# Head norms by batch, ScalarE normalizing each head, VectorE working on 512 columns

## What was changed

The statistics chain (tail_a, rs) runs per batch instead of per pair. ScalarE normalizes each head in place by `u * u_rs + u_off` (new step cen there); VectorE multiplies by the scale row and adds the residual, one operation of 512 columns per token tile for each. GpSimd forms both reciprocal deviations with one power, by a closed formula for the second. xn keeps only the columns that the projections read, in two tiles xn_a and xn_b. The x of pairs 1 and 2 is loaded into the tile of the attention probabilities, which isn't in use yet, so that three pairs of x can be loaded at the start. The gate products take the context part first. The output bias is added by one product of 512 columns in place of one or three smaller ones, and the transposes of 64 columns in nt become products with the identity. All five lists of steps have a new order (not shown); the warm products in them go from 39 to 25, of which 4 now stand ahead of the last output step.

```diff
@@ GpSimd
-            def tail_a(p):
-                pool.wait_ge(u_var, p + 1)
-                wait(pool, x1_ready, 2 * p)
-                pool.tensor_tensor(u_rs[:].rearrange("p g h -> p (g h)"), u_var_s[:].rearrange("p g h -> p (g h)"), minus_half[:], ALU.pow).then_inc(u_rstd, 1)
-
-            def rs(p):
-                pool.wait_ge(x1_ready, 2 * p + 2)
-                wait(pool, x12_ready, 2 * p)
-                own.link(rsqrt(r1[:], mv1[:, :, 1], EPS_X, G))
-                own.link(pool.tensor_tensor(rtmp[:], r1[:], r1[:], ALU.mult))
-                own.link(pool.tensor_tensor(rtmp[:], rtmp[:], mv1[:, :, 1], ALU.mult))
-                own.link(rsqrt(r2[:], rtmp[:], EPS_FFN, G))
...
+            def tail_a(p, b):
+                g = slice(b * T, (b + 1) * T)
+                pool.wait_ge(u_var, 2 * p + b + 1)
+                wait(pool, x1_ready, 2 * p - 1 + b if p else 0)
+                rs, off, var, neg = (t[:, g].rearrange("p t h -> p (t h)") for t in (u_rs, u_off, u_var_s, u_mean))
+                own.link(pool.tensor_tensor(rs, var, minus_half[:, 0:T * NH], ALU.pow))
+                pool.tensor_tensor(off, neg, rs, ALU.mult).then_inc(u_rstd, 1)
+
+            def rs(p, b):
+                g = slice(b * T, (b + 1) * T)
+                pool.wait_ge(x1_ready, 2 * p + b + 1)
+                wait(pool, x12_ready, 2 * p - 1 + b if p else 0)
+                own.mark(pool.tensor_scalar(r12[:, b, 0], mv1[:, g, 1], 1.0, EPS_X, ALU.mult, ALU.add))
+                own.link(pool.tensor_scalar(r12[:, b, 1], mv1[:, g, 1], 1.0 + EPS_FFN, EPS_X * EPS_FFN, ALU.mult, ALU.add))
+                r = r12[:, b].rearrange("p k t -> p (k t)")
+                own.link(pool.tensor_tensor(r, r, minus_half[:, 0:2 * T], ALU.pow))
...
             def xn_step(p, b):
...
-                for g in range(b * T, (b + 1) * T):
-                    ins = pool.tensor_scalar(xn[:, g], xr[p % 2][:, g], r2[:, g:g + 1], off2[:, g:g + 1], ALU.mult, ALU.add)
-                ins.then_inc(xn_ready, 1)
+                pool.tensor_scalar(xn_a[:, b], xr[p % 2][:, b * T], r12[:, b, 1, 0:1], off12[:, b, 1, 0:1], ALU.mult, ALU.add)
+                pool.tensor_scalar(xn_b[:, b], xr[p % 2][:, b * T + 1, 0:P], r12[:, b, 1, 1:2], off12[:, b, 1, 1:2], ALU.mult, ALU.add).then_inc(xn_ready, 1)
@@ VectorE
-            def cen(p, b):
-                dve.wait_ge(u_var, p + 1)
...
-                for g in range(b * T, (b + 1) * T):
-                    for h in range(NH):
-                        ins = dve.scalar_tensor_tensor(out=um[:, g, h, 0:DH], in0=um[:, g, h, 0:DH], scalar=u_mean[:, g, h:h + 1],
-                                                       in1=on_row[:, h * DH:(h + 1) * DH], op0=ALU.subtract, op1=ALU.mult)
...
             def nrm(p, b):
...
-                        ins = dve.scalar_tensor_tensor(out=x1, in0=um[:, g, h, 0:DH], scalar=u_rs[:, g, h:h + 1], in1=x1, op0=ALU.mult, op1=ALU.add)
+                dve.wait_ge(u_normed, 2 * p + b + 1)
+                dve.wait_ge(xr_loaded[p % 2], 16 * (p // 2 + 1))
+                for g in range(b * T, (b + 1) * T):
+                    v = um[:, g, :, 0:DH]
+                    n = own.mark(dve.tensor_tensor(v, v, on_row[:].rearrange("p (h d) -> p h d", h=NH), ALU.mult))
+                for t in range(T):
+                    g = b * T + t
+                    own.after(n - T + 1 + t)
+                    x1 = xr[p % 2][:, g].rearrange("p (h d) -> p h d", h=NH)
+                    ins = dve.tensor_tensor(x1, um[:, g, :, 0:DH], x1, ALU.add)
@@ ScalarE
+            def cen(p, b):
+                act.wait_ge(u_rstd, 2 * p + b + 1)
+                for g in range(b * T, (b + 1) * T):
+                    for h in range(NH):
+                        v = um[:, g, h, 0:DH]
+                        ins = add(v, v, u_off[:, g, h:h + 1], u_rs[:, g, h:h + 1])
+                ins.then_inc(u_normed, 1)
@@ x loads (SyncE) and where x lies
-        x_of = [xn if p == 1 else x_in for p in range(PAIRS)]
+        ahead = [prob[:, b].rearrange("p s u k -> p (s u k)").rearrange("p (g d) -> p g d", g=G) for b in range(PB)]
+        x_of = [ahead[p - 1] if 1 <= p <= PB else x_in for p in range(PAIRS)]
...
             def ldx(p, b):
-                if p > 1:
-                    q = 0 if p == 2 else p - 1
+                if p > PB:
+                    q = 0 if p == PB + 1 else p - 1
                     sp.wait_ge(xqt_ready, 4 * q + 2 * b + 2)
@@ TensorE: nt, then the output bias in o
-                            ins = pe.transpose(dst[:, n:n + TE], xn[0:TE, b * T, (2 + c) * P:(3 + c) * P], ident[0:TE, 0:TE])
+                            ins = mm(dst[:, n:n + TE], xn_a[:, b, (2 + c) * P:(3 + c) * P], ident[:, 0:TE], True, True)
...
-                mm(dst[:, 0:n], ones_r[:], ob_r[:, 0:n], True, False)
+                mm(dst[:], ones_r[e][:], ob_r[:], True, False)
...
                         late = dst[:, S + b * P:S + (b + 1) * P]
-                        mm(late, ones_r[:], ob_r[:, 0:P], False, False)
                         ins = mm(late, a0[:, S + b * P:S + (b + 1) * P], wo[:, 0, 0:P], False, True)
```

More of the change, by code:

```diff
@@ new lines @@
+        0.sx.0.0 0.sx.0.1 0.sx.0.2 0.sx.0.3 0.sx.1.0 0.sx.1.1 0.sx.1.2 0.u.0.0 0.u.0.1 0.u.0.2 0.u.0.3 0.u.1.0 0.u.1.1 1.cols 0.u.1.2 0.sx.1.3
+        1.sx.0.0 0.u.1.3 2.xt.0.0 2.xt.0.1 2.xt.1.0 2.xt.1.1 1.sx.0.1 1.u.0.0 2.gate 1.sx.0.2 1.u.0.1 1.sx.0.3 1.sx.1.0 1.sx.1.1 2.gsum 1.sx.1.2
+        1.u.0.2 1.sx.1.3 1.u.0.3 0.nt.0 1.u.1.0 0.nt.1 1.u.1.1 3.xt.0.0 1.u.1.2 0.k.0 0.q.0 1.u.1.3 0.q.1 0.v.0 0.s.0.0 0.k.1 3.xt.0.1 0.v.1 0.k.2
+        2.cols 0.v.2 3.xt.1.0 0.k.3 0.v.3 3.xt.1.1 1.nt.0 2.sx.0.0 0.s.0.1 1.nt.1 2.sx.0.1 0.s.1.0 3.gate 0.s.1.1 1.q.0 0.pt.0.0 1.q.1 2.u.0.0 1.k.0
@@ new lines @@
+        0.pt.0.1 1.k.1 3.gsum 2.u.0.1 2.sx.0.2 1.k.2 0.pt.0.2 1.s.0.0 0.pt.0.3 1.k.3 0.pt.1.0 2.sx.0.3 0.pt.1.1 2.u.0.2 0.pt.1.2 3.cols 2.u.0.3
+        0.pt.1.3 1.s.0.1 0.pv.0 1.s.1.0 0.pv.1 1.s.1.1 2.sx.1.0 0.o.0 1.pt.0.0 0.o.1 1.pt.0.1 1.v.0 2.sx.1.1 2.u.1.0 1.v.1 2.sx.1.2 1.v.2 2.u.1.1
+        1.v.3 1.pt.0.2 2.u.1.2 2.sx.1.3 1.pt.0.3 4.xt.0.0 1.pt.1.0 2.u.1.3 1.pt.1.1 4.xt.0.1 1.pt.1.2 4.xt.1.0 1.pt.1.3 4.xt.1.1 1.pv.0 3.sx.0.0
+        1.pv.1 4.gate 1.o.0 4.gsum 1.o.1 3.sx.0.1 3.u.0.0 3.sx.0.2 2.nt.0 3.u.0.1 3.sx.0.3 2.nt.1 3.u.0.2 3.sx.1.0 3.u.0.3 2.q.0 2.k.0 3.sx.1.1 2.v.0
@@ new lines @@
+        3.u.1.0 2.s.0.0 2.k.1 3.sx.1.2 2.v.1 3.u.1.1 3.sx.1.3 3.u.1.2 5.xt.0.0 3.u.1.3 4.cols 2.v.2 2.k.2 2.q.1 5.xt.0.1 2.k.3 5.xt.1.0 2.v.3 5.xt.1.1
+        2.s.0.1 5.gate 2.s.1.0 3.nt.0 4.sx.0.0 5.gsum 3.nt.1 4.sx.0.1 2.s.1.1 3.k.0 3.q.0 3.k.1 4.sx.0.2 3.q.1 2.pt.0.0 4.u.0.0 2.pt.0.1 3.k.2
+        2.pt.0.2 3.k.3 2.pt.0.3 3.s.0.0 2.pt.1.0 4.u.0.1 2.pt.1.1 4.u.0.2 2.pt.1.2 4.sx.0.3 2.pt.1.3 2.pv.0 3.s.0.1 2.pv.1 3.s.1.0 4.u.0.3 3.s.1.1
+        2.o.0 5.cols 2.o.1 4.sx.1.0 3.v.0 3.pt.0.0 3.v.1 4.u.1.0 3.pt.0.1 3.v.2 3.pt.0.2 4.sx.1.1 3.v.3 4.sx.1.2 3.pt.0.3 4.sx.1.3 4.u.1.1 6.xt.0.0
@@ new lines @@
+        3.pt.1.0 4.u.1.2 3.pt.1.1 4.u.1.3 3.pt.1.2 6.xt.0.1 3.pt.1.3 3.pv.0 3.pv.1 6.xt.1.0 5.sx.0.0 6.xt.1.1 3.o.0 5.u.0.0 6.gate 3.o.1 6.gsum
+        5.sx.0.1 4.nt.0 5.sx.0.2 4.nt.1 5.sx.0.3 5.u.0.1 5.sx.1.0 4.k.0 5.u.0.2 4.k.1 5.sx.1.1 5.u.0.3 4.q.0 5.u.1.0 5.sx.1.2 5.u.1.1 4.s.0.0 5.sx.1.3
+        5.u.1.2 4.q.1 5.u.1.3 4.k.2 4.v.0 4.k.3 6.cols 4.v.1 7.xt.0.0 4.s.0.1 4.v.2 7.xt.0.1 4.v.3 6.sx.0.0 4.pt.0.0 7.xt.1.0 4.s.1.0 7.xt.1.1
+        6.sx.0.1 5.nt.0 4.pt.0.1 5.nt.1 6.u.0.0 4.s.1.1 7.gate 5.q.0 4.pt.0.2 5.k.0 5.q.1 4.pt.0.3 5.s.0.0 4.pt.1.0 6.u.0.1 5.k.1 7.gsum 5.k.2
@@ new lines @@
+        3.cen.1 2.v.2 2.k.2 2.q.1 5.xt.0.1 5.xt.1.0 4.dec.0.1 2.k.3 5.xt.1.1 2.v.3 2.s.0.1 5.gate 3.nt.0 3.nt.1 4.dec.0.2 5.gsum 2.s.1.0 2.s.1.1 3.k.0
+        3.q.0 3.k.1 4.dec.0.3 3.q.1 2.pt.0.0 4.u.0.0 4.dec.1.0 2.pt.0.1 2.pt.0.2 3.k.2 2.pt.0.3 3.k.3 2.pt.1.0 5.lsg 4.u.0.1 2.pt.1.1 4.u.0.2
+        4.dec.1.1 2.pt.1.2 3.s.0.0 2.pt.1.3 4.dec.1.2 2.pv.0 3.s.0.1 2.pv.1 4.u.0.3 3.s.1.0 5.cols 4.cen.0 4.dec.1.3 3.pt.0.0 3.v.0 5.dec.0.0
+        5.dec.0.1 4.u.1.0 3.pt.0.1 3.v.1 3.s.1.1 3.v.2 3.pt.0.2 3.v.3 3.pt.0.3 4.u.1.1 6.xt.0.0 3.pt.1.0 4.u.1.2 3.pt.1.1 4.u.1.3 3.pt.1.2 5.dec.0.2
@@ new lines @@
+        3.pt.1.3 3.pv.0 6.xt.0.1 5.dec.0.3 3.pv.1 6.xt.1.0 4.cen.1 6.xt.1.1 5.u.0.0 5.dec.1.0 6.gate 5.dec.1.1 5.dec.1.2 6.gsum 4.nt.0 4.nt.1 5.u.0.1
+        6.lsg 5.dec.1.3 4.k.0 5.u.0.2 5.u.0.3 4.k.1 4.q.0 5.u.1.0 5.u.1.1 5.u.1.2 5.cen.0 4.s.0.0 5.u.1.3 4.q.1 4.v.0 4.k.2 6.cols 4.k.3 5.cen.1
+        6.dec.0.0 7.xt.0.0 4.s.0.1 4.v.1 4.v.2 7.xt.0.1 4.v.3 7.xt.1.0 6.dec.0.1 4.pt.0.0 7.xt.1.1 6.dec.0.2 5.nt.0 4.pt.0.1 5.nt.1 4.s.1.0 6.u.0.0
+        7.gate 4.s.1.1 4.pt.0.2 6.dec.0.3 5.k.0 5.q.0 5.q.1 4.pt.0.3 4.pt.1.0 6.u.0.1 7.gsum 5.k.1 7.lsg 5.k.2 4.pt.1.1 5.k.3 4.pt.1.2 4.pt.1.3
@@ L103 @@
-        0.x1s.0 0.nrm.1 0.x1s.1 1.sx.0.1 1.sx.0.2 2.lsg 1.sx.0.3 1.sx.1.0 3.xs.0 1.sx.1.1 1.ustat.0.0 1.sx.1.2 1.ustat.0.1 1.ustat.0.2 0.bias 1.sx.1.3
```

(104 more changed lines are left out.)

166 lines of the change are left out of this document (58 added, 108 removed).

## The program it belongs to

```python
# layer 1, per head h of 128 features
C  = (q @ k.T / sqrt(128)) * D            # D: causal decay from the gates
hs = C / (max(abs(sum(C)), exp(-m)) + 1e-6) @ v
hn = (hs - mean(hs)) * rsqrt(var(hs) + 1e-6) * scale[h]
x  = x + hn                               # q is layernorm(x), k = v = the context
# layer 2
xn = layernorm(layernorm(x)) * w + b      # eps 1e-5 in both
x  = layernorm(x) * 1 + x + attention(xn) # expert e uses features 0 : 512 / 2**e
```

## Baseline

| | |
|---|---|
| median of 3 runs | 472.14 us (469.24 to 472.75) |
| the profiled execution | 470.15 us, span 468.4 us |
| TensorE busy | 440.6 us, 94% |
| VectorE busy | 286.6 us, 61% |
| ScalarE busy | 293.9 us, 63% |
| GpSimd busy | 253.6 us, 54% |
| mean granted TensorE clock | 0.998 |

### One profiled run, no edit

How to read it: one execution, slowest core, us unless ns; L and a number is a source line. 1 busy time by engine, 2 the same in 40 slices (tenths; PEclk the granted TensorE clock), 3 DMA queues, 4 the chain that set the end, 5 groups by cost and what they waited for, 6 DMA issues and landing times.

```text
span 468.4 us, 9253 instructions
## 1 busy us (share of the span) xinstructions
PE 440.6 (94%) x3070; PEld 332.8 (71%) x3070; DVE 286.6 (61%) x836; ACT 293.9 (63%) x801; POOL 253.6 (54%) x434
## 2 busy tenths in 40 slices
PE   2878699999999999999999999999999999999994
PEld 2667477768777778668776777768776878577662
DVE  5468999454467789560478787933367959511222
ACT  2446363599967723797756943776868642696760
POOL 6546296959453276977038654883136147852230
PEclk9999999999999999999999999999999999999999
DMA  8778939121058149020138348200046060000033
GB/s 261 236 251 261 364 98 318 40 92 45 2 156 283 58 135 313 7 89 0 46 116 265 117 127 268 57 1 0 1 152 210 1 181 2 1 1 0 1 92 90
DMA packets 49620, 55.51 MB, mean 119 GB/s; under 512 B 2276, under 2 KB 35108, under 8 KB 49573
## 3 DMA queue, kind: packets, MB, share of 16 engines
q1 hardware_dynamic: 49572, 54.92, 37.2%
HBM read 46.46 MB, written 8.45 MB: 117 GB/s over the span
## 4 chain that ended last, share of the span: by engine, by line
PE 75%; POOL 9%; DVE 8%; issue 2%; DMA 2%; ACT 2%; DVEq 0%; ACTq 0%; POOLq 0%
PE gen L769 58%; PE attn L769 7%; PE gen L922 5%; PE gen L780 2%; DVE xr L596 2%; DVE um L583 2%; POOL x_off L422 1%; POOL u_rs L444 1%; DMA mb<-m_rows 1%; POOL xn L465 1%; DVE stat L602 1%; POOL x_in L429 1%; POOL r L417 1%; DMA x_in<-in_x 1%; POOL prob L478 1%
## 5 line engine op out<-in xcount | busy, mean ns | idle before, releaser
L478 POOL TENSOR_SCALAR prob<-prob,p_inv 128x256 f32<-128x256 f32 x128 | 63.1, 513 | 91.4 <-DVE p_inv L617 91.3
L612 DVE TENSOR_REDUCE neg_max<-attn 128x4 f32<-128x1024 f32 x32 | 39.0, 1220 | 60.6 <-PE attn L769 60.5
L737 ACT ACTIVATE prob<-attn,neg_max 128x256 f32<-128x256 f32 x128 | 59.0, 489 | 10.7 <-DVE neg_max L612 10.5
L769 PE MATMUL gen<-n,wk 128*128 128x256 f32 (+1 forms) x320 | 61.3, 339 | 0.0
L769 PE MATMUL gen<-wv,n 128*128 128x512 f32 x128 | 60.6, 596 | 0.0
L769 PE MATMUL gen<-vx,mb 128*128 128x129 f32 x384 | 52.9, 277 | 2.1 <-DVE mb L542 2.0
L769 PEld LDWEIGHTS gen<-n,wk 128*128 128x128 f32 x320 | 49.2, 191 | 7.5 <-issue 3.9
L769 PEld LDWEIGHTS gen<-vx,mb 128*128 128x128 f32 x384 | 48.0, 192 | 5.8 <-issue 3.1
L643 ACT ACTIVATE prob_t<-gen 128x512 f32<-128x512 f32 x64 | 37.9, 602 | 19.5 <-PE gen L922 19.2
L542 DVE SCALAR_TENSOR_TENSOR mb<-gen,mb 128x384 f32<-128x384 f32 x56 | 30.9, 554 | 30.5 <-PE gen L769 23.4
L643 ACT ACTIVATE um<-gen 128x258 f32<-128x258 f32 x64 | 24.7, 391 | 34.5 <-PE gen L769 34.0
(11 more groups left out here) (115 smaller groups left out, 846.4 us busy)
## 6 DMA issues: line engine op xcount, KB each, us to landing
kx_t<-in_ctx_t SPq DMA_DIRECT2D x16, 512.0 KB, 6.9
vx<-in_ctx SPq DMA_DIRECT2D x32, 256.0 KB, 6.4
mb<-m_rows SPq DMA_DIRECT2D x16, 512.0 KB, 5.7
xr<-in_x SPq DMA_DIRECT2D x8, 1024.0 KB, 6.3
x_in<-in_x SPq DMA_DIRECT2D x14, 512.0 KB, 4.2
out<-xr SPq DMA_DIRECT2D x8, 512.0 KB, 2.8
out<-xr SPq DMA_DIRECT2D x16, 256.0 KB, 3.6
xn<-in_x SPq DMA_DIRECT2D x2, 512.0 KB, 7.0
```

The source lines that it names most:

```text
L478: ins = pool.tensor_scalar(prob[:, b, s, u], prob[:, b, s, u], p_inv[:, b, j, u, i:i + 1], 1.0, ALU.mult, ALU.mult)
L612: dve.tensor_reduce(neg_max[:, b, j].rearrange("p u i -> p (u i)"), attn[n % 2][:].rearrange("p u (i k) -> p u i k", i=2), AX.X, ALU.max, ...
L737: ins = act.activation(prob[:, b, 2 * j + i, u], attn[n % 2][:, u, i * S:(i + 1) * S], ACT.Exp, bias=neg_max[:, b, j, u, i:i + 1], accum_o ...
L769: return pe.matmul(dst, lhs, rhs, start=first, stop=last, skip_group_check=True)
```

## Measured

The kernel now needs 2.1% more time.

The changed kernel takes 481.26 us (median of 4 runs, 480.94 to 481.71); the kernel before took 471.82 us beside it (4 runs). The ratio is 1.021, 95% interval 1.017 to 1.025: slower by about 2%, outside the range of the prediction.

The account below looks back on a forecast made before the run. The prediction took TensorE to bound the kernel wherever it is fed. Bias products 3, transposes minus 1, warming products 1 and opening 4 made 7 us off 472.14, so 465 us, 80% range 456 to 477.

Parts of the forecast that it names:

- The path in the middle of the kernel: From 60 to 450 us TensorE is busy nearly all the time; none of the moved ScalarE, VectorE or GpSimd work delays it.
- busy only 340 of 460 us: ScalarE over the whole kernel: it gains 128 head operations, 47 us, and would be busy some 340 of 460 us.
- The rival that the prediction named: ScalarE's 2.9 us head blocks delay freeing PSUM banks; 1 us stall at each of 16 gives 481 us; slower chance 0.16.
- a gain of 7 us: Whole kernel: bias products 3, transposes minus 1, warming products 1 and opening 4 sum to 7 us off 472.14.
- What VectorE's relief is worth: VectorE trades 71 us of head work for some 43 us; in the middle this is off the path, no gain counted.
- The bias products: TensorE's output bias: 32 products become 16 of 512 columns, near 5 us less by the rows, 3 us counted.
- The small transposes as products: On TensorE, the 32 small transposes become true products and cost 1 us more.
- The warming products: On TensorE, they fall from 39 to 25, 3.8 us less, much of it before waits; 1 us counts.
- The opening: First 60 us, TensorE idle 18.8: norms by batch and an earlier x load halve a chain, for 4 us.
- The powers split by batch: GpSimd's powers in the norm chain, split by batch, cost as much as before; the one before took 3.07 us.
- The price of 364 ns: ScalarE's 128-column row, taken as the cost of each of 128 added head operations, 47 us in all.

## Review

### Why the prediction was wrong

- **The path in the middle of the kernel.** The prediction said that in the middle none of the moved work lies on TensorE's path, since ScalarE would be busy only 340 of 460 us. The busy time was right (341.1 us), the conclusion wrong, and this is the main cause of the outcome: the 128 head normalizations on ScalarE, 50.9 us, cost 13.9 us of kernel time for seven eighths of them. With one of eight operations left in each block and nothing else altered, the changed kernel took 467.4 us in place of 481.3. TensorE's idle time between 60 and 450 us went from 2.9 us before to 14.2 us, and back to 2.8 us in that run; 10.1 us of it were waits for ScalarE to empty a PSUM bank, 9.3 us of them begun during a block of head operations or within 2.5 us of its end. ScalarE works its list in order, and a block of eight holds it 3.2 us.
- **What the placement alone cost.** The placement on ScalarE is not the whole of it. With the head operations back on VectorE, by batch and in the new orders, the kernel took 478.4 us: 2.9 us less than the changed kernel and 7 us more than the kernel before. So in these orders, with the chain by batch and the other parts of the change, the head work costs 13.9 us on ScalarE and some 11.0 us on VectorE, both against the kernel with one of eight operations.
- **A share of busy time was taken for room.** 71% leaves 29% idle over the whole, but much of ScalarE's idle time was waiting for TensorE in between its steps (in the changed kernel the two longest entries of its waits between 60 and 450 us, 17.8 and 14.3 us, are for TensorE), not slack that a block fits into. The same 128 operations added to the kernel before, with nothing depending on them, cost 28 us in blocks (499.6 us) and 14.5 us spread one by one (485.9 us).
- **The rival that the prediction named.** It said that a stall of 1 us at each of 16 blocks would give 481 us, and gave slower by over 1% a chance of 0.16. The idle time added in the middle was 11.3 us by 16 blocks, 0.7 us each in the mean, with ten stalls of 0.4 to 1.8 us in place of sixteen equal ones. The mechanism and nearly the size were in hand; the chance given to it was the error. That the time came out at 481 us to the microsecond is luck: the rival's sum started from a gain of 7 us, of which the kernel with one of eight head operations showed 4.
- **What VectorE's relief is worth.** The prediction gave it nothing. With seven eighths of the centrings left out of the kernel before (24 us of busy time), it took 469.0 us, 3.1 us less: small, as said. So the trade was bad in the old orders: there seven eighths of the centrings cost some 3 us on VectorE, and 128 operations like the new ones cost 14.5 to 28 us on ScalarE.
- **TensorE's own work.** The bias products went from 12.4 to 7.7 us of TensorE's time, near the 5 us that were named. The small transposes as products went from 32 records and 5.4 us to 64 and 8.5 us, 3.1 us more where 1 us was forecast. The Trainium skill, "Perfetto Trace Analysis", "Optimizing Tensor Performance", says to use a transpose and not a standard matmul for a transposition; the trace agrees. The warming products went from 10.5 to 7.9 us, 2.6 us less. Together that is 4.2 us less, but TensorE's busy total rose from 440.6 to 444.5 us, partly by the u products, from 52.9 to 56.1 us. All of that rise lies between 30 and 60 us (8.2 to 11.5 us), where the granted clock was 0.83 to 0.92 in place of 1.00.
- **The opening.** Norms by batch and an earlier x load were to win 4 us; nothing arrived. TensorE had the same busy time ahead of it at 60 us (399.4 and 400.3 us). It idled 15.8 us in the first 60 us in place of 18.8, at a granted clock of 0.94 in place of 1.00, and by an estimate from these figures 0.06 of 60 us, 3.6 us of full speed, took back what the 3.0 us had won. The powers split by batch were to cost as much as before: one takes 1763 ns for half of the elements that took 3068, so two batches cost 15% more GpSimd time, and the power in the chain is less than halved.
- **What stays open.** Cutting the head operations cuts ScalarE's occupancy and the norm chain at once. The list of waits speaks for occupancy (10.1 of 13.9 us named between 60 and 450 us), and the added operations show that occupancy alone is enough in the old orders; how the 14 us divide was not measured. Nor was it measured which of the new orders, the chain by batch and the other parts costs the 7 us that stay with the head work back on VectorE; TensorE then waited for the late xn (5.9 us) in place of for ScalarE. So what this form needs is either less head work or orders made for where it stands; whether such orders exist wasn't tried.

### What to carry to other kernels

When TensorE is dense and the same in-order engine empties its banks, cost a block of new work on that engine by the longest time in which it empties nothing, against the work that TensorE can still do meanwhile, and not by the engine's busy share alone. Before moving work off an engine, ask what its removal is worth in the trace: leave most of it out in one run. Then undo the move alone, with the new order kept: here that gave back 2.9 of 13.9 us, which leaving the work out cannot show. Breaking a block up helps where nothing waits for its end; where a chain runs through it, measure, since each piece then stands behind other steps' waits.

The Trainium skill, "Perfetto Trace Analysis", "Optimizing Scalar/DVE Operations", says that where ScalarE or VectorE isn't saturated but causes bubbles on other engines, "breaking up instructions may allow work to be completed sooner". These runs show both sides, for splitting a block of instructions: 13.7 us less for added operations that nobody waits for, 29 us more for the head operations that VectorE waits for.

### What the runs showed of the hardware

- A ScalarE operation of 128 columns that reads and writes SBUF, with scale and bias from a tile, takes 483 ns in the median (484 in the mean), and in a block of eight one starts every 0.39 us ((3.19 - 0.48) / 7). The price of 364 ns that the prediction took for it is that of an operation (a) that reads PSUM with only its bias from a tile. The one of the same width that reads PSUM with scale and bias from a tile (n) took 457 ns in the mean, and the exponential that reads SBUF with only its bias from a tile (mb) 397. So the scale from a tile goes with some 90 ns and the SBUF source with some 30. The Trainium skill, "VectorE: DVE Perf Modes", "The TRN2 errata — SBUF-src ops pay a fixed extra latency per instruction", has ScalarE from SBUF slower than from PSUM (224 against 172 cycles of fixed cost); the trace agrees in the direction (484 against 457 ns, 397 against 364).
- GpSimd's power is not in proportion to its elements: 3068 ns for 16 columns, 1763 for 8, 1010 for 4 and 725 for 2.
- The granted clock stood at 0.83 between 30 and 40 us in the changed kernel, and at 0.92 and 0.91 in the next two stretches of 10 us, where it was 1.00 in the kernel before. TensorE had been busy from 10 to 30.8 us, then idled 2.95 us, and was busy again for 1 us when the clock went to the lower of its two levels, 1.2 GHz, for some 3.4 us. It did so again from 48.4 us, when TensorE had idled since 45.7 us:

```profile
33.71 6.05 PE L788 MATMUL gen<-vx,mb 128*128 128x129 f32 x36 [2.95 <-DVE mb L559]
```

```profile
32.00:34.00 2.00, 0.29 (x2) 0.32 (x3) 1.94 (x6) 1.99 (x6) 2.00 (x4) 1.00 0.60 120
34.00:36.00 2.00, 2.00 (x15) 2.00 (x14) 1.38 (x5) 1.54 (x5) 2.00 (x4) 0.68 1.04 403
36.00:38.00 2.00, 2.00 (x11) 2.00 (x11) 1.79 (x6) 1.78 (x6) 0.13 (x1) 0.50 1.09 382
```

The kernel with one head operation per batch showed 0.83 between 30 and 40 us too, with 3.4 us idle, and its mean clock was 0.991 against 0.992: the clock does not explain the 13.9 us between the two. In the kernel with split blocks, with a mean clock of 0.966, it is not a side matter.
